# Self-attention's first chunk: three reorderings around the exponentials, a key evacuation and a value product

**Profiler page.** One profiled execution on the slowest core, in us unless ns is written; L12 is line 12 of the kernel. 1 busy time (PEld: TensorE's weight loads), 2 busy tenths in 40 slices (PEclk: granted clock), 3 DMA queues, 4 the chain that ended last, 5 costly groups with the idle time before them and its releaser, 6 DMA issues.

```text
span 511.5 us, 10053 instructions
## 1 busy us (share of the span) xinstructions
PE 484.9 (95%) x4151; PEld 368.1 (72%) x4160; DVE 363.0 (71%) x773; ACT 229.4 (45%) x336; POOL 166.9 (33%) x144
## 2 busy tenths in 40 slices
PE   8699999999879999999999999999999999888885
PEld 4576767777658787777888778787778776565564
DVE  5877786866478974478976458886646864899884
ACT  4666565642543213333232333241333234578895
POOL 4323444350000799997404000324000134034100
PEclk9999999999999999999999999999999999999999
DMA  4724233510330011120000000000000000000001
GB/s 115 207 38 147 57 113 56 152 44 1 122 107 1 21 43 42 42 68 5 1 2 0 2 1 1 1 0 1 1 2 1 0 1 1 0 22 31 32 31 53
DMA packets 21340, 20.07 MB, mean 39 GB/s; under 512 B 9136, under 2 KB 17200, under 8 KB 21296
## 3 DMA queue, kind: packets, MB, share of 16 engines
q1 hardware_dynamic: 20832, 18.98, 12.9%
q10 hardware_dynamic: 464, 0.46, 0.3%
HBM read 15.76 MB, written 2.10 MB: 35 GB/s over the span
## 4 chain that ended last, share of the span: by engine, by line
PE 83%; ACT 7%; DVE 6%; issue 4%; POOL 0%; ACTq 0%; DVEq 0%; POOLq 0%
PE psum L1137 16%; PE psum L1139 15%; PE psum L1138 15%; PE psum L373 10%; PE psum L1385 7%; PE psum L1481 7%; PE psum L1225 3%; PE psum L1203 3%; PE psum L1293 2%; PE psum L1428 2%; PE psum L1449 2%; ACT hidT L700 2%; PE psum L1332 1%; ACT pT_sb L585 1%; ACT silu L685 1%
## 5 line engine op out<-in xcount | busy, mean ns | idle before, releaser
L1054 DVE TENSOR_REDUCE small<-psum 128x8 f32<-128x512 f32 x32 | 22.1, 690 | 67.0 <-PE psum L1481 67.0
L650 ACT CAST oT_hi<-psum 128x512 fp32r<-128x512 f32 x64 | 34.3, 588 | 67.1 <-PE psum L1385 66.9
L467 POOL TENSOR_TENSOR rstd<-veps,power 128x4 f32<-128x4 f32 (+1 forms) x11 | 13.8, 1254 | 141.0 <-DVE mv L792 140.9
L1137 PE MATMUL psum<-oT_hi,wo_hi 128*128 128x512 f32 x128 | 55.6, 434 | 0.0
L739 ACT COPY pT_sb<-psum 128x512 f32<-128x512 f32 x32 | 18.8, 587 | 79.8 <-PE psum L373 79.8
L1137 PE MATMUL psum<-hT_hi,wq_hi 128*128 128x512 f32 x128 | 51.2, 400 | 1.2 <-DVE kT L838 1.1
L844 DVE TENSOR_TENSOR qT_sb<-psum,cosq 128x512 f32<-128x512 f32 x64 | 43.8, 684 | 11.6 <-PE psum L1139 11.4
L1139 PE MATMUL psum<-oT_lo,wo_hi 128*128 128x512 f32 x128 | 50.8, 397 | 0.0
L1138 PE MATMUL psum<-oT_hi,wo_lo 128*128 128x512 f32 x128 | 50.6, 395 | 0.0
L1139 PE MATMUL psum<-hT_lo,wq_hi 128*128 128x512 f32 x128 | 50.1, 392 | 0.0
L1138 PE MATMUL psum<-hT_hi,wq_lo 128*128 128x512 f32 x128 | 50.1, 391 | 0.0
(11 more groups left out here) (148 smaller groups left out, 1077.1 us busy)
## 6 DMA issues: line engine op xcount, KB each, us to landing
stage<-a_wq SPq DMA_DIRECT2D x8, 256.0 KB, 3.8
stage<-a_wo SPq DMA_DIRECT2D x8, 256.0 KB, 2.8
wgv<-f_wgvT SPq DMA_DIRECT2D x4, 512.0 KB, 3.9
stage<-f_wgvT SPq DMA_DIRECT2D x8, 256.0 KB, 2.7
out<-xres SPq DMA_DIRECT2D x16, 128.0 KB, 1.7
xres<-x SPq DMA_DIRECT2D x3, 512.0 KB, 5.3
kbd<-kraw SPq DMA_DIRECT2D x48, 32.0 KB, 2.1
wdown<-f_woutT SPq DMA_DIRECT2D x4, 256.0 KB, 4.1
```

Source lines behind the costliest of these rows:

```text
L650: nc.scalar.copy(o_rows(oT_hi, g, s, e), bank(4 + e).rearrange("p (t h q) -> p t h q", t=2, h=GH)).then_inc(p2_oh, 1)
L1054: nc.vector.tensor_reduce(small[:, 4, 0:CB], ps, AX.X, ALU.max).then_inc(p2_mx, 1)
L1137: nc.tensor.matmul(dst, w_hi, m_hi, start=k == 0, stop=False)
```

**Starting point.**

| | before |
|---|---|
| time, median of 3 runs | 513.44 us (513.18 to 515.65) |
| time of the profiled execution | 513.45 us |
| its span in the profile | 511.5 us |
| TensorE matmul (PE) busy | 484.9 us, 95% |
| VectorE (DVE) busy | 363.0 us, 71% |
| ScalarE (ACT) busy | 229.4 us, 45% |
| chain that ended last, PE's share | 83% |

**Task.**

```python
q = (x @ Wq)...; k = (x @ Wk)...; v = (x @ Wv)...
q = q * cq + rotate_half(q) * cq
k = k * ck + rotate_half(k) * ck
k = jnp.repeat(k, G, axis=1); v = jnp.repeat(v, G, axis=1)
attn = jax.nn.softmax(jnp.einsum('bhnd,bhmd->bhnm', q, k) * scale, axis=-1)
out = jnp.einsum('bhnm,bhmd->bhnd', attn, v) ... @ Wo
# feed-forward weights
s = jnp.clip(jnp.mean(jnp.abs(w)), 1e-05); q = jnp.clip(jnp.round(w / s), -1.0, 1.0) * s
```

**Modification.** Four instructions or waits of the first chunk are moved, and none is added or taken out. ScalarE's sum of a weight slice moves from behind the copies of a pair to right behind its exponential. VectorE's evacuation of the second pair's odd query moves from in front of the row sums to behind the multiplication. VectorE's evacuation of key 3 moves in front of the low parts of the fourth pair. The first value product waits for the two value tiles that each of its halves reads, where its first half waited for all four.

```diff
@@ ScalarE, phase_2
                     nc.scalar.activation(s2_sb, s2_sb, ACT.Exp).then_inc(p2_e, 1)
+                    if first and i < CHUNKS:
+                        sum_slices(i)
...
                         v_front(c, 2 * i)
                         v_front(c, 2 * i + 1)
-                    if first and i < CHUNKS:
-                        sum_slices(i)
@@ VectorE, phase_2
                     else:
                         evacuate_q(c, 2 * i + 2)
-                    if first and i < 2:
+                    if first and i == 0:
                         evacuate_q(c, 2 * i + 3)
                     dve.wait_ge(p2_e, n + 1)
...
+                    if first and i == 3:
+                        evacuate_k(c, 3)
                     for b, g, s in weighted:
                         if filled:
                             o_low(b, g, s, 0)
                         o_low(b, g, s, 1)
-                    if first and i == 3:
-                        evacuate_k(c, 3)
-                    if i < PAIRS - 1 and not (first and i < 2):
+                    if i < PAIRS - 1 and not (first and i == 0):
                         evacuate_q(c, 2 * i + 3)
@@ TensorE
             def weight_v(c, g, s):
                 pe.wait_ge(p2_pe, c * PAIRS + 2 * g + 2)
-                if g == 0 and s == 0:
-                    pe.wait_ge(p2_ve, c * CT + CT)
+                if g == 0:
+                    pe.wait_ge(p2_ve, c * CT + 2 * s + 2)
```

**After the run.** Faster: a run takes 0.82% less time than it did.

The changed kernel takes 509.66 us (median of 4, 509.4 to 510.37) where the kernel before takes 513.4 us (median of 4, 513.18 to 515.65). The ratio is 0.9918, with a 95% interval of 0.9900 to 0.9935. A second comparison gave 510.21 us against 513.67 us, a ratio of 0.9928 (0.9914 to 0.9942).

A forecast was written before the change was run, and what follows sets the result against it. The prediction took TensorE, busy 95% of the span, to bound the kernel. Gains of 1.0, 0.8 and 1.15 us sum to 2.95 us (0.57%), giving 510.5 us, 8 times in 10 between 509.6 and 511.9 us.

The forecast's parts named there:

- The mechanism: In the first self-attention chunk TensorE still stands idle; the time it gets back there moves everything behind it.
- the sum: Gains at three TensorE waits in the first self-attention chunk, 1.0, 0.8 and 1.15 us, add to 2.95 us, 0.57%.
- the first stall: Second pair's transposes start 0.98 us after the projections; exponential behind weight sums, row sums behind query evacuation; gain 1.0 us.
- The second and third: First value product waits 0.77 us for fourth value copy, gain 0.8; tenth query projection 1.14 us for key evacuation, gain 1.15.
- The stalls said to stay: 0.45 us for a low part and 0.98 us at fourth pair's transposes stay; their chains start from the scores.
- The way to the other side: A moved weight sum waits for its slice, holding up ScalarE some 2 us in two pairs: about 514.5 us, thought unlikely.

**Why the change gains what it does, and where the prediction fell short.**

The main cause: TensorE sets the pace, and the change takes away three of its waits in the first self-attention chunk, which cost 1.13 us, 0.86 us and 1.20 us. From the first pair's scores to the fifth pair's ("the stretch") TensorE takes 32.32 us where it took 35.51 us, 3.19 us less, and from there to the last matmul both kernels take 355.2 us. The kernel as a whole went from 513.4 to 509.66 us, a ratio of 0.9918, and in a second comparison from 513.67 to 510.21 us, a ratio of 0.9928.

- **The mechanism, right.** The forecast was that TensorE would get its idle time back and that all behind it would move forward by as much. It does, to the end.
- **The step that failed: the sum.** The forecast was 2.95 us, 1.0 + 0.8 + 1.15, and so 510.5 us with a range from 509.6 us. It fell short in two ways, by the size of its terms and by a term for the clock that it didn't have.
- **Its terms, a little small.** In the trace they are 1.13, 0.86 and 1.20, 3.19 us together. Each was read mainly from the idle time in front of an instruction, and that is less than a stall costs: back-to-back matmuls start 0.23 us apart but are recorded as 0.39 us long, so that at the first stall the record of the last matmul covers 0.16 us of the wait behind it. At the other two it covers less: without the wait the next instruction starts 0.08 and 0.06 us before the record in front of it ends. The Trainium skill says on its page "Trainium Kernel Development and Optimization", in the section "Performance Expectations", that matmul busy time is a bad measure of how close a kernel is to its roofline, because matmuls are pipelined; the 0.39 against 0.23 us here shows them pipelined.
- **What the sum left out.** It took the profiled execution of the kernel before, with a granted clock of 1.00 throughout, for every execution. On one chip 8 of 17 executions of the kernel before had a mean clock of 0.996 or 0.997 and took 514.2 to 514.7 us, the others 512.7 to 513.7 us. Two further executions at 0.997 were profiled: in both the clock falls at 151.3 to 151.5 us, just behind the wait for the key evacuation, and the stretch takes 37.0 and 37.1 us instead of 35.5. None of the four profiles of kernels without the waits for the value copy and the key has a fall there, and of 16 executions of such kernels on the chip of the 17 one had a mean clock of 0.997 or less, with its fall near the start of the kernel; with these two waits put back it was 5 of 12. So the change also spares about 1.5 us in some of the executions. If half of them are of this kind, that is 3.2 + 0.75, about 3.9 us on average, an estimate; the two ratios stand for 4.2 us (0.9900 to 0.9935) and 3.7 us (0.9914 to 0.9942).
- **How far this explains the miss.** Applied to 513.44 us the ratio 0.9918 gives 509.2 us, below the range, whose lower end left no room for the clock; the median itself, 509.66 us, lies at that end. Without the clock's falls the sum would have done: in the second comparison the executions with a mean clock of 0.998 or more have medians of 513.08 us (9 of the kernel before) and 510.21 us (5 of the changed one), 2.9 us apart. For the first comparison the part of the clock isn't shown. Three of its four executions of the kernel before took 513.18 to 513.44 us, and the clock of the fourth, of 515.65 us, isn't on record. The two profiled executions differ by 3.57 us without a fall in the chunk: 3.19 us, and 0.38 us of scatter before it.
- **The first stall, right for half of its reason.** The forecast named two causes, weight sums in front of the exponential and a query evacuation in front of the row sums. With the evacuation put back alone, the stall returned whole (1.18 us, 511.41 us), although the exponential was early. With the sums put back alone the stretch was only 0.40 us longer. The evacuation was the binding wait; the sums became one only once it was gone.
- **The second and third, right.** With the value wait and the key evacuation put back together, TensorE was 2.05 us later at the tenth query projection, as the sum of the two says. The kernel took 512.72 us as a median of all its executions and 511.89 us as a median of the seven with a mean clock of 0.999 or more.
- **The stalls said to stay, right.** The 0.45 us for a low part and the 0.98 us at the fourth pair's transposes stand in the changed kernel as before.
- **The way to the other side did not come.** The forecast feared that a moved sum would wait for its slice. No sum did; the slices were loaded earlier too, the second from 123.8 us instead of 129.3 us.

What stays open: which of the two waits, for the value copy or for the key evacuation, makes the clock fall, or whether it takes both. They were put back together only. The 0.98 us at the fourth pair's transposes, which the changed kernel keeps, brought none in its profiles. That the other executions with a lower mean clock lose it in the stretch is inferred from the profiled ones and from how rare they are without the two waits; the time lost doesn't tell, since a fall near the start of the kernel, seen in one profile with and one without these waits, costs much the same (the first scores come 1.0 to 1.4 us later).

**What to carry to other kernels.**

On an in-order engine, ask of each instruction in front of a critical one when its own input comes, not how long it takes: an evacuation of 0.69 us held the row sums for 1.6 us because its projection ended late. Where two things hold the same chain, undo each alone, since the one that was named first may bring nothing by itself. Price a stall by the shift of the same instruction in two traces rather than by the idle time shown, and look at the granted clock of several executions, not of one.

**What the hardware showed.**

TensorE's granted clock fell behind short waits. In the kernel before, TensorE was busy 2.45 of the 4 us from 146 us, with single waits of 0.98 and 1.14 us, and then in part of the executions the clock went from 1.00 to 0.50, the lower of its two levels (1.2 against 2.4 GHz), which makes a mean of 0.68 over the 4 us from 150 us, and was full again by 158 us. Matmuls then started 0.43 us apart for 0.23 us. The cost was 1.5 us. In another execution of the same kernel TensorE was busy 2.58 of these 4 us, with the same two waits, and the clock stayed at 1.00.

The same fall was seen near the start, where TensorE also idles. In all eight profiles it is busy 2.27 of the 4 us from 16 us, and in two of them, one of the changed kernel, the clock is then 0.50 from 22 to 24 us. In these two the first scores came at 118.88 and 118.65 us, in the other six at 117.44 to 117.84 us.

So the same waits bring the fall in one execution and not in the next. The Trainium skill's page "TensorE: Matmul & The Clock Gate" says in its Part 1 that a gate sets the clock by how busy TensorE has been recently, and that the point of the switch to full clock varies from run to run. The traces here agree with the first, as the falls stand behind waits; of the second they show that the fall itself comes in some executions only.
